# Gathering no row for the padding slots of a mixture-of-experts loop, and loading part of its down weights once

**Profiler page.** One profiled execution on the slowest core, in us unless ns is written; L12 is line 12 of the kernel. 1 busy time (PEld: TensorE's weight loads), 2 busy tenths in 40 slices (PEclk: granted clock), 3 DMA queues, 4 the chain that ended last, 5 costly groups with the idle time before them and its releaser, 6 DMA issues.

```text
span 676.2 us, 11455 instructions
## 1 busy us (share of the span) xinstructions
PE 485.5 (72%) x2166; PEld 338.2 (50%) x2167; DVE 358.9 (53%) x940; ACT 305.0 (45%) x596; POOL 290.3 (43%) x262
## 2 busy tenths in 40 slices
PE   0335476458557557146599699999999999899992
PEld 0223444436534536034375466666666666565671
DVE  3485778888796671899232344344433343243430
ACT  0145285267166343046253455445555445345541
POOL 7031534525146221200343555655655554455563
PEclk9998678659567655559699999999999999999997
DMA  7039231014004003000268799999999998989874
GB/s 253 0 129 329 70 125 63 0 49 172 0 0 151 9 4 125 4 0 0 68 151 196 175 248 260 245 249 276 273 252 252 249 258 207 235 203 241 191 126 77
DMA packets 57453, 100.02 MB, mean 148 GB/s; under 512 B 9120, under 2 KB 27552, under 8 KB 57440
## 3 DMA queue, kind: packets, MB, share of 16 engines
q1 hardware_dynamic: 41648, 61.16, 27.8%
q0 software_dynamic: 15792, 38.71, 27.5%
HBM read 72.83 MB, written 27.02 MB: 148 GB/s over the span
## 4 chain that ended last, share of the span: by engine, by line
PE 34%; DVE 18%; DMA 18%; issue 11%; ACT 8%; POOL 6%; POOLq 2%; DVEq 1%; ACTq 1%
DMA out_rows<-f_grid,tok_out 14%; PE pH L920 13%; DMA got<-rows,tok_now 3%; PE pB L822 3%; PE pT L908 3%; POOL b_grid L465 2%; PE pT L791 2%; DVE rmax L1056 2%; DVE f_cmax L1014 2%; ACT f_grid L612 2%; ACT f_qT L628 2%; PE pB L936 1%; PE pB L941 1%; PE pB L939 1%; PE pB L942 1%
## 5 line engine op out<-in xcount | busy, mean ns | idle before, releaser
L920 PE MATMUL pH<-wgu,f_grid 128*128 x552 | 193.2, 493 | 0.3
L554 POOL DMA_INDIRECT out_rows<-f_grid,tok_out x68 | 113.4, 1668 | 58.1 <-ACT f_grid L726 35.2
L920 PEld LDWEIGHTS pH<-wgu,f_grid 128*128 128x128 f32 x552 | 100.0, 191 | 60.3 <-issue 5.6
L541 POOL DMA_INDIRECT got<-rows,tok_now x71 | 70.7, 996 | 99.1 <-PE pT L908 63.3
L1321 DVE TENSOR_TENSOR hT_low<-pA,hT_high 128x256 fp32r<-128x256 f32 x68 | 28.9, 425 | 107.3 <-ACT hT_high L714 107.3
L1315 DVE TENSOR_TENSOR f_grid<-f_grid,pH 128x192 f32<-128x192 f32 x69 | 24.5, 354 | 70.6 <-ACT f_grid L718 68.9
L908 PE MATMUL pT<-ident,got 128*128 128x128 f32 x284 | 44.2, 279 | 16.0 <-DMA got<-rows,tok_now 11.0
L726 ACT ACTIVATE f_grid<-pB,wt 128x512 f32<-128x512 f32 x68 | 46.8, 688 | 19.2 <-PE pB L942 19.0
L908 PEld LDWEIGHTS pT<-ident,got 128*128 128x128 f32 x284 | 34.9, 142 | 29.6 <-DMA got<-rows,tok_now 14.0
L718 ACT ACTIVATE f_grid<-pH 128x192 f32<-128x192 f32 x69 | 22.6, 327 | 59.6 <-PE pH L920 59.4
L724 ACT ACTIVATE tok_out<-tok_i 128x1 int32 x68 | 13.6, 201 | 77.9 <-DMA out_rows<-f_grid,tok_out 66.2
(11 more groups left out here) (208 smaller groups left out, 1009.7 us busy)
## 6 DMA issues: line engine op xcount, KB each, us to landing
wgu<-in_L_ffn_gate_up_proj SPq DMA_DIRECT2D x128, 192.0 KB
wd<-in_L_ffn_down_proj SPq DMA_DIRECT2D x32, 256.0 KB
wd<-in_L_ffn_down_proj SPq DMA_DIRECT2D x64, 128.0 KB
x_in<-in_x SPq DMA_DIRECT2D x4, 1024.0 KB, 5.7
w_in<-in_fside_BxS2xS SPq DMA_DIRECT2D x4, 1024.0 KB, 5.5
out_rows<-b_prod SPq DMA_DIRECT2D x4, 1024.0 KB, 4.3
rows<-x2n SPq DMA_DIRECT2D x4, 1024.0 KB, 4.2
w_in<-in_ctx SPq DMA_DIRECT2D x4, 512.0 KB, 4.1
```

The lines of the kernel that those rows point to most:

```text
L541: pool.indirect_dma_start(out=got[q][:], out_offset=None, in_=rows, in_offset=bass.IndirectOffsetOnAxis(ap=tok_now[q][:, 0:1], axis=0)).th ...
L554: pool.indirect_dma_start(out=out, out_offset=bass.IndirectOffsetOnAxis(ap=tok_out[q][:, 0:1], axis=0), in_=yy[q], in_offset=None, compute ...
L920: mm = nc.tensor.matmul(pH[q][:, 0:GU], gT[q][:, c, :], wgu[:, bass.ds(slot, 1), c, :], start=(c == 0), stop=(c == DC - 1))
```

**Old kernel.**

- time, median of 3: 676.0 us (673.56 to 677.34)
- profiled execution: its time / span in the profile: 677.89 / 676.2 us
- busy: TensorE / its weight loads: 485.5 us (72%) / 338.2 us (50%)
- busy: VectorE / ScalarE / GpSimd: 358.9 us (53%) / 305.0 us (45%) / 290.3 us (43%)
- moved by DMA: 57453 packets, 100.02 MB
- issued for gathers, `got<-rows,tok_now`: 73
- issued for scatters, `out_rows<-f_grid,tok_out`: 68
- loads of the 64 last rows of the down weights: 64, of 128 KB each

**Task.**

```python
x = x + tanh(g_xattn[0]) * smooth_quant_ffn(layernorm(x), fside, ctx)      # int8-like, per batch entry
h = layernorm(x).reshape(-1, 512)
probs = softmax(h @ gate_weight.T)                 # 32 experts
top_vals, top_idx = top_k(probs, 8)
num_keep = min(sum(cumsum(top_vals / sum(top_vals)) < 0.8) + 1, 8)
rw = top_vals * (arange(8) < num_keep); rw = rw / sum(rw)
combine = sum(one_hot(top_idx, 32) * rw[..., None], axis=1)               # token x expert
for w_gu, w_d, ce in zip(gate_up_proj, down_proj, combine.T):             # 384 x 512, 512 x 192
    g, u = split(h @ w_gu.T, 2)
    acc = acc + (silu(g) * u) @ w_d.T * ce[:, None]
x = x + tanh(g_ffn[0]) * acc
```

**Change tried.** Gathers take their row numbers from a new table, `take_i`. It has the token's row for a used slot and a number beyond the table for a padding slot; the gather's bounds check lets such a slot move nothing. The two gather buffers are zeroed once by VectorE when the plan is made, and the number of the expert of a padding slot (`eid_f`) is set out of range so that its weight is zero. The scatters keep their row numbers (`tok_i`). The last 64 rows of an expert's down weights are loaded once, into the lower 64 partitions; the upper ones are set to zero once at the start of the kernel, and VectorE writes the low part from the lower partitions to the upper ones. ScalarE's rounding is unchanged.

```diff
+        take_i = front.wscale[:, 0:TABW].bitcast(I32)
...
                 sp.dma_start(wd[:, r, 0, :], down_t[bass.ds(e, 1), 0:P, :].rearrange("a p n -> p (a n)")).then_inc(w_landed[r], 16)
-                for side in range(2):
-                    sp.dma_start(wd[side * FREST:(side + 1) * FREST, r, 1, :],
-                                 down_t[bass.ds(e, 1), P:F, :].rearrange("a p n -> p (a n)")).then_inc(w_landed[r], 16)
+                sp.dma_start(wd[0:FREST, r, 1, :], down_t[bass.ds(e, 1), P:F, :].rearrange("a p n -> p (a n)")).then_inc(w_landed[r], 16)
...
-                sp.wait_ge(w_landed[r], 16 * (DC + 3) * times)
+                sp.wait_ge(w_landed[r], 16 * (DC + 2) * times)
...
                 pool.indirect_dma_start(out=got[q][:], out_offset=None, in_=rows,
-                                        in_offset=bass.IndirectOffsetOnAxis(ap=tok_now[q][:, 0:1], axis=0)
-                                        ).then_inc(gathered[q], 16)
+                                        in_offset=bass.IndirectOffsetOnAxis(ap=tok_now[q][:, 0:1], axis=0),
+                                        bounds_check=N + P - 1, oob_is_err=False).then_inc(gathered[q], 16)
...
             nc.vector.memset(keep[:], 1.0)
+            step(nc.vector.memset(wd[FREST:P, :, 1, :], 0.0))
             statistics(front, 0)
...
             step(nc.vector.memset(crowded_i[:, 0:1], 16))
+            step(nc.vector.memset(take_i[:, TILES:TABW], 2 * N))
+            for q in range(2):
+                step(nc.vector.memset(got[q][:], 0.0))
...
             settle()
+            step(nc.vector.scalar_tensor_tensor(out=take_i[:, 0:TILES], in0=empty, scalar=float(2 * N), in1=tok_f[:, 0:TILES],
+                                                op0=ALU.mult, op1=ALU.add))
+            step(nc.vector.scalar_tensor_tensor(out=eid_f[:, 0:TILES], in0=empty, scalar=float(E), in1=eid_f[:, 0:TILES],
+                                                op0=ALU.mult, op1=ALU.add))
             step(nc.vector.tensor_tensor(crowded_i[:, 1:TILES], empty[:, 1:TILES], empty[:, 0:TILES - 1], ALU.max))
...
-                nc.vector.tensor_copy(tok_now[q][:, 0:1], tok_i[:, bass.ds(i, 1)]).then_inc(idx_ready, 1)
+                nc.vector.tensor_copy(tok_now[q][:, 0:1], take_i[:, bass.ds(i, 1)]).then_inc(idx_ready, 1)
...
-                under = d_high[FREST:P, bass.ds(e % RING, 1), 1, :]
-                nc.vector.tensor_tensor(under, wd[FREST:P, bass.ds(e % RING, 1), 1, :], under.bitcast(F32),
-                                        ALU.subtract).then_inc(low_ready, 1)
+                nc.vector.tensor_tensor(d_high[FREST:P, bass.ds(e % RING, 1), 1, :], wd[0:FREST, bass.ds(e % RING, 1), 1, :],
+                                        d_high[0:FREST, bass.ds(e % RING, 1), 1, :].bitcast(F32), ALU.subtract).then_inc(low_ready, 1)
```

More of the change, by code:

```diff
@@ L561, in _ @@
                 pool.indirect_dma_start(out=got[i][:], out_offset=None, in_=rows,
-                                        in_offset=bass.IndirectOffsetOnAxis(ap=tok_now[i][:, 0:1], axis=0)
-                                        ).then_inc(gathered[i], 16)
+                                        in_offset=bass.IndirectOffsetOnAxis(ap=tok_now[i][:, 0:1], axis=0),
+                                        bounds_check=N + P - 1, oob_is_err=False).then_inc(gathered[i], 16)
             for i in range(2, 5):
```

**After the run.** The kernel needs nearly the same time, 0.43% less.

The changed kernel takes 674.02 us (median of 22 runs, 669.23 to 679.39) where the kernel before, timed beside it, takes 676.33 us (673.56 to 680.6): a ratio of 0.9957, with a 95% interval of 0.9939 to 0.9974. That is 2.9 us of 676.33, with 1.8 to 4.1 us inside the interval. The profiled execution spans 673.2 us, against 676.2 us.

What follows compares the result with a forecast made beforehand. The prediction took TensorE and the transfers to be level in the expert loop, with time to gain only where TensorE stands still. 676.0 - 9 (waits) + 4 (VectorE's additions) = 671 us, range 661 to 682.

Steps and rivals of the forecast that it cites:

- The price: Ahead of the expert loop: VectorE's additions cost 2.2 us at the start and about 1.8 us before the plan is ready.
- The gain: In the expert loop: some 9 of TensorE's 22.7 us of waits go as gathers and scatters land sooner.
- Its place: TensorE's waits from about 328 us to the end, 22.7 us, 11.0 for a gather; mostly gather waits were to go.
- The rule behind it: Expert loop, as at 450 to 480 us: with TensorE busy 29.97 of 30 us, fewer bytes buy nothing.
- The mechanism: In the expert loop: fewer bytes let gathers and scatters land sooner, cutting some 9 us of TensorE's waits.
- The two savings in one sum: Expert loop: 4.2 MB of weights and padding rows of about 20 MB of gathers, together credited with some 9 us.
- The danger: GpSimd's bounds check lengthens gathers, delaying scatters: 0.15 us per tile over 68 tiles, no gain, 690 us; chance of slower 0.19.

**Why the prediction was nearly right.**

The main cause of the measured outcome: loading the last 64 rows of the down weights once instead of twice shortens the expert loop, by 7.0 of 322.7 us with the single load alone, and about half of what the loop gains is spent ahead of it on VectorE's additions. With the single load alone, its memset hidden in a wait, the kernel took 0.9876 of the time before (0.985 to 0.9903); with VectorE's additions alone it took 1.0052 of it; the whole change took 0.9957.

1. The forecast: 671 us, between 661 and 682, likeliest faster. It took 674.02 us, 0.9957 of the time before (0.9939 to 0.9974). The side was right and the size too large, 5 us for 2.9. That it came so near is in part luck: the gain was looked for in waits that couldn't give it (4), and a gain that was ruled out (5) filled in.

2. The price: VectorE's additions delay everything by 4 us, 2.2 at the start and 1.8 in the plan. This held. In the trace they took 2.35 and 1.63 us on the path; with them alone the kernel was 3.5 us slower (1.0052, 1.0023 to 1.0081), and with the memsets moved into a wait of VectorE the changed kernel reached 0.990 (0.9874 to 0.9925) instead of 0.9957.

3. The gain: 9 us in the loop. It gained 7.85 us in one trace of the changed kernel and 7.2 us in that with the memsets hidden. Less 3.5 to 4.0 us for the additions that gives 3.2 to 4.4 us, beside the measured 2.9 (1.8 to 4.1); this mis-sized term is the larger part of the miss.

4. Its place: TensorE's 22.7 us of waits, mostly those for gathers. This step failed. 8.1 us of the 22.7 was the wait for the very first gather, which opens the loop and didn't shrink (it became 9.7 us). Of the other 14.6 us, of which only 2.9 were for gathers, 4.1 went.

5. The rule behind it: where TensorE is busy 29.97 of 30 us, fewer bytes buy nothing. This step failed too. From tile 15 to tile 48, nearly all of it such a stretch, the loop gained 4.55 us: 153.12 us became 148.57 (by one trace each; two traces with the transfers of before differ by 1.7 us there). A busy share of 99% hid that tiles took 4.64 us where 4.39 would do. Without the weight loads the tiles took 4.39 us, and TensorE was no less busy (144.96 of 144.96 us). The Trainium skill, "Perfetto Trace Analysis", section "Identifying the Most-Contended Engine", says that the busy share of matmuls misjudges TensorE's headroom, and names as better measures the share of peak that the matmul work makes and the busy share of weight loads (into the array). The trace agrees as far as it goes: for those 33 tiles weight loads into the array were busy 101.76 us in the kernel before and 101.76 us with the single load of the 64 rows, so that their share rose from 66.5 to 68.6%, while matmuls counted as busy fell from 152.03 to 148.19 us with the time of the stretch, over 99% in both.

6. The mechanism: fewer bytes make gathers and scatters land sooner. Right in part, and it is the scatter that matters, the slow ones above all. ScalarE waits for the scatter two tiles back before it copies new row numbers, and its later work, which the down products need, waits behind that. A wait under about 2 us costs the next two tiles little (0.1 us on average in the seven traces), one of 2.75 to 3 us costs 1.0 us; the part of the waits beyond 2 us came to 22.1 us before, 13.5 us with the single load alone, 14.2 us with the change and 3.5 us where the changed kernel loads no weights in the loop, with loops of 322.7, 315.7, 314.85 and 301 us. Without these loads the kernel took 660.39 us (one run). The average scatter took 6.08 us before and 6.01 us with the single load, so sooner on average is not shown for it; one scatter in ten took longer than 7.85 us before and than 7.38 us with it. The scatters are issued by GpSimd, the weight loads by SyncE. The Trainium skill, "DMA: Bandwidth & Descriptors", section "Issuing engines are not separate DMA queues", says that transfers of different issuers run on the same 16 DMA engines and interleave; the run without the loads agrees, since scatters that took 5.89 us on average beside the weight loads of the changed kernel took 4.90 us without them.

7. The two savings in one sum: 4.2 MB of weights and the padding rows, with no word on which of them buys the time. They are not alike. With the padding rows skipped alone the kernel took 0.9981 of the time before (0.9956 to 1.0007), although that saves 5.0 MB and as much transfer time (16.0 us of the mean engine) as the weights do (15.7 us). On top of the single load it bought nothing either: with their memsets hidden, both together took 670.53 us and the single load alone 667.9 us, with loops of 315.5 and 315.7 us. A good part of the padding lies where nothing waits: 1.7 of its 5.0 MB in the last ten tiles, which took 4.5 us each anyway. Whether that is all of it stays open: in the dense stretch 1.6 MB of padding bought 1.5 us, which is within the 1.7 us between two traces with the same transfers, and 2.1 MB of weights 4.9 us.

8. The danger: the bounds check makes GpSimd's gathers much longer. It doesn't: the median gather instruction took 1050 ns in the changed kernel and 989 ns before, 0.06 us more a tile where 0.15 us was feared. Whether these 0.06 us, which each scatter in the same queue waits behind, eat part of what the skipped rows save, no run separates.

**What to carry to other kernels.**

Read headroom from the distance between the same instruction of successive tiles, not from TensorE's busy share: 99% busy held over 5% of slack here (4.64 us a tile for 4.39). Before you count waits as recoverable, take out the one that opens the stage. When bytes are taken away, ask in which tiles they lie and which transfer is waited for there; and put one-time preparation into a wait of its engine: moving the memsets there took the changed kernel from 0.9957 to 0.990 of the time before.

**What the runs showed of the hardware that was not expected.**

- A gather whose slots are out of bounds still counts as many packets: 15792 on the GpSimd queue before and after, while the bytes fell from 38.71 to 33.72 MB and the queue's time from 186.0 to 25.9% x 673.2 = 174.4 us. With the padding skipped alone 10251 packets of the whole kernel were under 512 B, against 9120 before: skipped rows leave small packets behind.
- VectorE's memset of 64 x 2048 f32 took 1.76 us, 0.86 ns an element; the estimate from its arithmetic rows was 1.1 ns.
- After the longer wait for the first gather TensorE's granted clock was 0.50 from 328 to 336 us (0.67 before), which is its lower level of 1.2 GHz, and the first tile's eight gate and up matmuls ran 4.79 us, against 3.96 us in the kernel before and 2.84 us for the next tile: about 0.8 us of the first tile's delay of 4.57 us came that way. The clock fell inside the loop too, to 0.75 from 380 to 386 us of the changed kernel's trace, in a gap of TensorE of 1.09 us shortly after one of 1.28 us.
- The part before the loop ended at different times in traces with the same work on its path: the plan's first operation started at 318.49 us in the kernel before, and at 314.94 and 314.54 us with the single load alone and with the skipped padding alone. A delay of 2 us ahead of the loop can't be read from the starts in two traces; the operations themselves and the timed runs show it.
